# One tower kernel on one core: dense feed-forward and quantised input in one stage, convolution taps read from PSUM, channel blocks innermost

## The edit

- `load_dense` (new) loads the dense weights into `region_a` in a SP list of the attention's block, a stage earlier than before.
- `dense_and_bits` (new) takes the place of `experts`, `bit_weights` and `bit_input`. Unit u is (chunk u // 2, half u % 2), so both halves of a chunk follow each other. PSUM is split: the two `y_ps` of before become one (`combined` is waited for one unit back), and the two banks that this frees take all turning. DVE makes the ternary weights and quantises a chunk after its second half in passes of up to four tiles (`quantize`), with one addition on ACT (`scale_up`). The quantised input is kept already multiplied by its unit, as a high and a low float32r part (`x_high`, `x_low`), and `w1T` becomes float32r.
- `bit_layers` (new) is unrolled. It multiplies the high and the low part (4 matmuls of 512 columns for a block instead of 2), reads the taps straight from PSUM (no `pad`; the outer taps are 127 of 128 positions), and has `h_ps` and `taps` four deep. `act_h` lies in `k.rows` and `k.xT` as [p, row, m] with the eight blocks innermost: SiLU writes with a step of 8 floats (32 bytes), the reduction over m reads in order, POOL multiplies in four pieces of 128 rows, ACT does the first rounding step per piece and DVE the second, and PE loads `q` with a step of 8 bf16 (16 bytes).
- Small tables of layer 0 move into `region_a`.

```diff
+            if rope:
+                @block.sync
+                def _(sp):
+                    load_dense(k, sp)
...
+def load_dense(k, sp):
...
+    for n in range(2):
+        sp.dma_start(w1[:, n], from_w1[:, n]).then_inc(k.load_dense.sem, 16)
+        sp.dma_start(w2[:, n], from_w2[:, n]).then_inc(k.load_dense.sem, 16)
...
+                def second(u):
+                    pe.wait_ge(sig("hidden").sem, sig("hidden").nth(F * u + F - 1))
+                    if u:
+                        pe.wait_ge(sig("combined").sem, sig("combined").nth(u - 1))
+                    for j in range(CHUNK):
                         for f in range(F):
...
+                            last = nc.tensor.matmul(y_ps[:, j], hid[u % 2][:, f, P * j:P * (j + 1)],
+                                                    w2_sb[:, u % 2, f, :], start=(f == 0), stop=(f == F - 1))
...
+                for u in range(UNITS + 1):
+                    if u < UNITS:
+                        first(u)
+                    if u == 1:
+                        weight_means()
+                    if u == 3:
+                        turn_weights(2)
+                        turn_weights(3)
+                    if u >= 4 and u % 2 == 0:
+                        turn_input(CHUNK * (u - 4) // 2 + 2)
+                        turn_input(CHUNK * (u - 4) // 2 + 3)
+                    if u:
+                        second(u - 1)
+                    if u == 2:
+                        turn_weights(0)
+                        turn_weights(1)
+                    if u >= 3 and u % 2:
+                        turn_input(CHUNK * (u - 3) // 2)
+                        turn_input(CHUNK * (u - 3) // 2 + 1)
+                for t in range(TILES - CHUNK, TILES):
+                    turn_input(t)
...
+                def scale_up(c):
+                    act.wait_ge(sig("unit").sem, sig("unit").nth(c))
+                    for j in range(CHUNK):
+                        last = nc.scalar.activation(x[:, c % 2, j], x[:, c % 2, j], ACT.Identity, bias=k.round[:],
+                                                    scale=factor[:, j:j + 1])
+                    last.then_inc(sig("scaled").sem, 1)
+                def keep_high(t):
+                    act.wait_ge(sig("xT").sem, sig("xT").nth(t))
+                    nc.scalar.copy(bits.x_high[:, :, P * t:P * (t + 1)], halves(turn_ps[t % 2])
...
+                def quantize(c):
+                    to = x[:, c % 2]
+                    dve.wait_ge(sig("combined").sem, sig("combined").nth(2 * c + 1))
...
+                    link(last)
+                    link(nc.vector.tensor_reduce(top[:], to, AX_X, ALU.max, apply_absolute_value=True))
+                    link(nc.vector.tensor_scalar(top[:], top[:], 1e-5, None, ALU.max))
+                    link(nc.vector.reciprocal(inv[:], top[:]))
+                    nc.vector.tensor_scalar(factor[:], inv[:], 127.0, None, ALU.mult).then_inc(sig("unit").sem, 1)
+                    link(nc.vector.tensor_scalar(step[:], top[:], 1.0 / 127.0, mean[:, 0:1], ALU.mult, ALU.mult))
+                    dve.wait_ge(sig("scaled").sem, sig("scaled").nth(c))
+                    link(nc.vector.tensor_scalar(to, to, ROUND, 127.0, ALU.subtract, ALU.min))
...
+                def low_part(t):
+                    dve.wait_ge(sig("high").sem, sig("high").nth(t))
+                    at = slice(P * t, P * (t + 1))
+                    nc.vector.tensor_tensor(bits.x_low[:, :, at], halves(turn_ps[t % 2]),
+                                            bits.x_high[:, :, at].bitcast(F32), ALU.subtract).then_inc(sig("low").sem, 1)
...
+        taps = sb("taps", [P, DEEP, CHUNK, S])
+        act_h = [k.rows[:].rearrange("p t d -> p (t d)").rearrange("p (n m) -> p n m", m=CT),
+                 k.xT[:].rearrange("p t n -> p (t n)").rearrange("p (n m) -> p n m", m=CT)]
+        q = sb("q", [P, WIDE, CT], BF16)
...
+                    def op(c):
+                        u = CT * c + m
+                        if u >= DEEP:
+                            pe.wait_ge(sig("taps").sem, sig("taps").nth(u - DEEP))
                         for t in range(KT):
...
+                            for rows in (bits.x_high, bits.x_low):
+                                last = nc.tensor.matmul(h_ps[u % DEEP][:].rearrange("p b s -> p (b s)"),
+                                                        bits.w1T[:, t, P * m:P * (m + 1)],
+                                                        rows[:, t, c * WIDE:(c + 1) * WIDE],
+                                                        start=(t == 0 and rows is bits.x_high),
+                                                        stop=(t == KT - 1 and rows is bits.x_low))
                         last.then_inc(sig("hidden_ps").sem, 1)
                     return op
...
-                            last = nc.tensor.matmul(y_ps[:, j], q[:, m, P * j:P * (j + 1)], w2T[:, m, :],
+                            last = nc.tensor.matmul(y_ps[:, j], q[:, P * j:P * (j + 1), m], bits.w2T[:, m, :],
                                                     start=(m == 0), stop=(m == CT - 1))
-                    last.then_inc(sig("y_ps").sem, 1)
...
+                        if j % 2:
...
+                run([(0, hidden(0)), (0, hidden(1)), (1, turn_highest), (0, hidden(2)), (1, spread_scale), (0, hidden(3)),
+                     (0, hidden(4)), (0, hidden(5)), (0, hidden(6)), (0, hidden(7)), (1, output)])
...
-                        nc.scalar.activation(by_seq(act_h[n][:, m]), taps[m % 2][:], ACT.Silu
+                    def op(c):
+                        u = CT * c + m
+                        act.wait_ge(sig("taps").sem, sig("taps").nth(u))
+                        if c >= 2 and m == 0:
+                            act.wait_ge(sig("rounded").sem, sig("rounded").nth(c - 2))
+                        nc.scalar.activation(by_seq(act_h[c % 2][:, :, m]), taps[:, u % DEEP], ACT.Silu
...
+                def scale_up(i):
+                    def op(c):
+                        act.wait_ge(sig("scaled").sem, sig("scaled").nth(PIECES * c + i))
+                        part = piece(act_h[c % 2], i)
+                        nc.scalar.activation(part, part, ACT.Identity, bias=k.round[:], scale=127.0
+                                             ).then_inc(sig("shifted").sem, 1)
+                    return op
+                run([(0, middle_tap(0)), (0, middle_tap(1)), (0, silu(0)), (0, middle_tap(2)), (0, silu(1)),
+                     (1, keep_scale), (0, middle_tap(3)), (0, silu(2)), (0, middle_tap(4)), (1, scale_up(0)),
+                     (0, silu(3)), (0, middle_tap(5)), (1, scale_up(1)), (0, silu(4)), (0, middle_tap(6)),
+                     (1, scale_up(2)), (0, silu(5)), (1, scale_up(3)), (0, middle_tap(7)), (0, silu(6)), (0, silu(7))])
...
-                    nc.gpsimd.tensor_tensor(act_h[n][:], act_h[n][:], spread(scale_bc[:].unsqueeze(1), [P, CT, WIDE]),
-                                            ALU.mult).then_inc(sig("scaled").sem, 1)
-                run(pool, [(1, scale)])
+                    for i in range(PIECES):
+                        part = piece(act_h[c % 2], i)
+                        nc.gpsimd.tensor_tensor(part, part, spread(scale_bc[:, c % 2, P * i:P * (i + 1)].unsqueeze(2), [P, P, CT]),
+                                                ALU.mult).then_inc(sig("scaled").sem, 1)
...
+                def outer_taps(m):
+                    def op(c):
+                        u = CT * c + m
+                        to, source = taps[:, u % DEEP], h_ps[u % DEEP]
+                        dve.wait_ge(sig("middle_tap").sem, sig("middle_tap").nth(u))
+                        nc.vector.scalar_tensor_tensor(to[:, :, 1:S], source[:, :, 0:S - 1], k.conv_w[:, m, 0:1],
+                                                       to[:, :, 1:S], ALU.mult, ALU.add).then_inc(sig("first_tap").sem, 1)
+                        dve.wait_ge(sig("first_tap").sem, sig("first_tap").nth(u))
+                        nc.vector.scalar_tensor_tensor(to[:, :, 0:S - 1], source[:, :, 1:S], k.conv_w[:, m, 2:3],
+                                                       to[:, :, 0:S - 1], ALU.mult, ALU.add).then_inc(sig("taps").sem, 1)
...
+                def find_highest(c):
+                    dve.wait_ge(sig("hidden").sem, sig("hidden").nth(CT * c + CT - 1))
+                    nc.vector.tensor_reduce(highest[:], act_h[c % 2], AX_X, ALU.max,
+                                            apply_absolute_value=True).then_inc(sig("highest").sem, 1)
+                def round_off(i):
+                    def op(c):
+                        if c and i == 0:
+                            dve.wait_ge(sig("y_ps").sem, sig("y_ps").nth(2 * c - 1))
+                        dve.wait_ge(sig("shifted").sem, sig("shifted").nth(PIECES * c + i))
+                        last = nc.vector.tensor_scalar(piece(q, i), piece(act_h[c % 2], i), ROUND, 127.0, ALU.subtract,
+                                                       ALU.min)
...
```

(14 more changed lines are left out.)

540 lines of the change are left out of this document (236 added, 304 removed).

## The computation

```
h = h + relu(x2 @ W1 + b1) @ W2 + b2            # x2: the normalised rows of the attention
x = layer_norm(h)
xq = clip(round(x * s), -128, 127) / s          # s = 127 / max|x| of the row
w1q, w2q = ternary(w1), ternary(w2)             # -1, 0 or 1 times the mean |w|
y = xq @ w1q.T                                  # 1,024 channels
y = silu(conv1d(y, conv_w, width 3) + conv_b)   # along the 128 positions
h = h + quantise(y) @ w2q.T                     # per row, over the 1,024 channels
```

## Where the time went without the edit

| | us |
|---|---|
| median of 3 runs (2001.06 to 2003.82) | 2002.53 |
| the profiled execution, its own time | 2002.0 |
| its span in the trace | 2000.2 |
| PE busy, over the span | 1283.7 (64%) |
| DVE busy, over the span | 1013.2 (51%) |
| mean granted TensorE clock | 0.789 of full speed |

### Its profile

One profiled execution on the slowest core, in us unless ns is written; L12 is line 12 of the kernel. 1 busy time (PEld: TensorE's weight loads), 2 busy tenths in 40 slices (PEclk: granted clock), 3 DMA queues, 4 the chain that ended last, 5 costly groups with the idle time before them and its releaser, 6 DMA issues. The chain is left out here.

```text
span 2000.2 us, 25102 instructions
## 1 busy us (share of the span) xinstructions
PE 1283.7 (64%) x8940; PEld 897.8 (45%) x8943; DVE 1013.2 (51%) x2342; ACT 436.3 (22%) x920; POOL 474.6 (24%) x715
## 2 busy tenths in 40 slices
PE   4888995089922999499442332582206638886998
PEld 4556774067721677356310111341205526664443
DVE  1685766012226787401588775336206634443786
ACT  0232332011111444222133222221105610000100
POOL 0002210600045443200011112341751145431000
PEclk9898998589975999799755566555659967777899
DMA  3700000244222000200000000000216633310001
GB/s 112 292 0 2 2 2 2 66 136 142 95 69 31 2 2 2 60 26 1 18 0 0 0 0 0 0 0 1 80 40 194 208 111 49 46 33 0 0 0 42
DMA packets 71295, 93.45 MB, mean 47 GB/s; under 512 B 33785, under 2 KB 52896, under 8 KB 69401
## 3 DMA queue, kind: packets, MB, share of 16 engines
q1 hardware_dynamic: 59417, 66.93, 10.2%
q0 software_dynamic: 11776, 25.14, 5.5%
HBM read 58.52 MB, written 41.94 MB: 50 GB/s over the span
## 5 line engine op out<-in xcount | busy, mean ns | idle before, releaser
L1125 POOL DMA_INDIRECT xT<-moe_rows_out,moe_back x96 | 98.3, 1024 | 220.0 <-DMA moe_rows_out<-experts_y 177.4
L2728 PE MATMUL mixture_pair_ps<-region_a,mixture_xT 128*128 128x512 f32 x256 | 122.7, 607 | 0.0
L1116 POOL DMA_INDIRECT moe_rows_in<-rows,moe_to x96 | 93.8, 977 | 85.2 <-POOLq L1031 39.1
L2550 PE MATMUL hyena_a_ps<-hyena_w_taps,hyena_padded 128*128 128x256 f32 x192 | 80.3, 602 | 0.0
L1246 DVE COPY experts_xT<-experts_turn_ps 128x256 f32<-128x256 f32 x40 | 15.7, 421 | 118.1 <-PE experts_turn_ps L1197 118.1
L2690 DVE SCALAR_TENSOR_TENSOR h<-mixture_pair_ps,mixture_share,h 128x256 f32 (+1 forms) x128 | 61.9, 484 | 25.4 <-PE mixture_pair_ps L2728 23.0
L1763 POOL TENSOR_TENSOR bit_layers_hidden<-bit_layers_hidden,bit_layers_scale_bc 128x4096 f32<-128x4096 f32 x4 | 35.2, 8806 | 160.3 <-ACT bit_layers_scale_bc L1749 160.3
L1210 PE MATMUL experts_hidden_ps<-experts_xT,experts_w 128*128 128x320 f32 x256 | 72.4, 442 | 0.6 <-DVE experts_xT L1246 0.6
L1723 PE MATMUL bit_layers_y_ps<-bitlinear_w2T,bit_layers_q 128*128 128x256 bf16 x128 | 23.5, 370 | 76.4 <-DVE bit_layers_q L1816 76.4
L1350 DVE TENSOR_TENSOR h<-experts_y_ps,h 128x256 f32<-128x256 f32 x32 | 11.3, 416 | 119.2 <-PE experts_y_ps L1320 119.2
L2302 PE MATMUL swiglu_x_ps<-const_sb,swiglu_x 128*128 128x128 f32 x128 | 20.7, 290 | 79.1 <-DMA swiglu_x<-moe_rows_in 79.1
(11 more groups left out here) (483 smaller groups left out, 3339.3 us busy)
## 6 DMA issues: line engine op xcount, KB each, us to landing
moe_rows_in<-xT SPq DMA_DIRECT2D x13, 1024.0 KB, 13.9
experts_w<-in_L_ffn_w SPq DMA_DIRECT2D x16, 512.0 KB, 5.5
swiglu_x<-moe_rows_in SPq DMA_DIRECT2D x32, 256.0 KB, 3.2
moe_rows_out<-swiglu_y POOLq DMA_DIRECT2D x32, 256.0 KB, 2.6
swiglu_raw<-in_L_ffn_W SPq DMA_DIRECT2D x96, 64.0 KB, 2.2
experts_x<-moe_rows_in SPq DMA_DIRECT2D x8, 640.0 KB, 6.6
moe_rows_out<-experts_y SPq DMA_DIRECT2D x8, 640.0 KB, 3.7
region_b<-in_L_ffn_w SPq DMA_DIRECT2D x2, 1024.0 KB
```

The source lines that it names most:

```text
L1116: nc.gpsimd.indirect_dma_start(moe.rows_in, bass.IndirectOffsetOnAxis(moe.to[:, j, t:t + 1], axis=0), k.rows[:, t, :], None, bounds_check= ...
L1125: nc.gpsimd.indirect_dma_start(to[:, j], None, moe.rows_out, bass.IndirectOffsetOnAxis(moe.back[:, j, t:t + 1], axis=0), bounds_check=moe. ...
L2550: nc.tensor.matmul(a_ps[n][:, 0:D], padded[:, n, f, j:j + S], w_taps[:, j, f], start=False, stop=(j == 2 and f == KT - 1))
L2728: last = nc.tensor.matmul(pair_ps[q][:], xT[:, n, f], expert_w[:, 2 * q:2 * q + 2, f, :], start=(f == 0), stop=(f == KT - 1))
```

## Measured

Change in run time: -5.7%.

| | before | changed |
|---|---|---|
| median of the runs | 2002.97 us | 1889.72 us (1887.12 to 1890.21, 4 runs) |
| ratio to before | | 0.9433, 95% interval 0.9417 to 0.945 |
| span of the profiled execution | 2000.2 us | 1885.3 us |
| mean granted clock | 0.789 | 0.819 |

The change saves 113 us, where 101 were forecast (1902). First the changed kernel's busy time by stretch, as in the earlier trace rows: the columns are the stretch, its length, then for each engine busy time and instructions, TensorE's granted clock, the mean busy share of the DMA engines, and GB/s. The second line is the dense stage up to its last matmul, the third its tail, the fourth `bit_layers`.

The account below looks back on a forecast made before the run. It took DVE work and waits around it (272 us, PE having room) as the bound. `bit_layers` starting at 978.3 plus 157.6 gave 1135.9 against 1236.3, 100.4 less: 2002.0 - 100.4 = 1901.6, forecast 1902 us, range 1880 to 1930.

Parts of the forecast that it names:

- ring of steps: A later chunk of `bit_layers`: taps, reduction, turn, scale, spread, POOL pieces, roundings and output in sequence, 37.1 us.
- The dense weights' wait: Before the first dense matmul: loading the weights during the attention lets PE start at 837.9, 13.8 us less.
- Turning and rounding behind the dense matmuls: Dense stage: added transposes and a small matmul cost PE 10.5 us; DVE's and ACT's work is hidden.
- The tail: Dense stage after its last `second`: combining, norm, quantising and turning not covered, 16.0 us.
- Chunk 0: Start of `bit_layers`: DVE sets the pace at 1.53 us a block, chunk 1 starts 15.7 us in.
- The period: Later chunks of `bit_layers`: each takes 37.1 us, counted three times; before, about 50.
- rival 3: `bit_layers`: DVE taps still held beside POOL, up to 9.6 us per chunk, 29 in all: 1931 us; chance 0.08.
- The rest: End of `bit_layers`: the third 37.1 us period, then the last chunk's reduction through output and addition, 30.6 us.
- Rival 2: `bit_layers`: strided SiLU writes and output weight loads cost 1.55 times, 20 us more: 1922 us; chance 0.22.
- Rival 4: `bit_layers`: PE stays at 2.4 GHz, roundings slip between pieces, output 3.5, period about 32: 1884 us; chance 0.15.
- Rival 5: Dense stage: PE waits in each unit and falls to 1.2 GHz, 113 us more: 2015 us; chance 0.03.

Follow-up runs that it names:

- Late_weights: Changed kernel with the dense weights' loads put back to the start of the dense stage, behind the quantised weights' loads; median 1900.35 us.
- Silu_flat: Changed kernel where SiLU alone writes its block contiguously (output no longer the reference's); `bit_layers` 148.5 against 152.0 us, median 1878.95 us.
- load_flat: Changed kernel where only PE's weight loads of the output read 128 neighbouring values (output not the reference's); `bit_layers` 152.0 us, median 1890.40 us.
- No_lag: Changed kernel with each dense unit's second matmuls right behind its own first ones; dense stage 150.2 against 135.3 us, median 1905.87 us.
- blocks_outer: Changed kernel with the channel blocks outermost again in the SiLU values, rounded copy and pieces; `bit_layers` 165.3 against 152.0 us, median 1904.17 us.
- two_pieces: Changed kernel with POOL's multiplication, ACT's scale pass and DVE's rounding in two pieces instead of four; `bit_layers` 155.2 us, median 1894.19 us.

## Afterwards

### Why the prediction was right, and where its terms were off

The mechanism was as forecast: the wait for the weights went, the work of DVE moved under the dense matmuls, and a chunk of `bit_layers` follows the ring of steps that the prediction walks through. The sizes were off by 12 us in the changed stages, nearly all in one direction.

**The dense weights' wait.** Predicted 13.8 us; from the attention's last matmul to the first dense one it went from 15.3 to 1.7, 13.5. Late_weights shows it as a cost of its own that does not come back. PE started at 836.46 (predicted 837.9), since the stages before ended 1.7 us earlier, which lies within the spread of that point from trace to trace.

**Turning and rounding behind the dense matmuls.** The mechanism held: clock 0.98, and PE waited visibly only once under the dense matmuls, 1.3 us (the 1.9 for `bits_x_low` in the row below, less 0.6 in the tail). The size of the added PE work was wrong, 119.1 - 113.1 = 6.0 instead of 10.5 us:

```profile
L1384 PE MATMUL dense_turn_ps<-const_sb,region_a 128*128 128x128 f32 x32 | 5.9, 314 | 13.9 <-DVE region_a L1522 12.0 <-DVE bits_x_low L1528 1.9
L1374 PE MATMUL dense_turn_ps<-ident,rows 128*128 128x128 bf16 x32 | 2.1, 219 | 0.0
```

The prediction priced a tile's fp32 transposes at 0.45 us from the row of `L1647`, an fp32 matmul that takes two records. A transpose takes one: these are 32 records for 32 transposes, two a tile. Under the dense matmuls one starts every 0.11 us, so that twelve tiles cost 12 x 0.22 = 2.6 us instead of 5.4. The bf16 ones start every 0.056 us and cost 1.8 instead of 3.5. With the wait of 1.3 and the small matmul this makes 5.9 of the 6.0. (The busy times in the rows are larger, because each group's last record overlaps with what follows.) **The tail** was 16.25 us with the change of stage, predicted 16.8. So `bit_layers` began 64.5 us earlier instead of 58.0: 4.5 from the added work, 1.4 from the start, 0.6 from the tail.

**Chunk 0** was 1.7 us longer than predicted (first tap of chunk 1 19.2 us in, not 17.5): the strided SiLU made ACT the pace, 1.65 us a block instead of 1.53. Silu_flat, with the same tap at 17.3, shows it. (The terms of this sum add up to 15.8, not 15.7.)

**The period**: 35.0 and 36.2 for 37.1, so that chunk 3 had its first tap 71.2 us behind that of chunk 1 instead of 74.2. The reduction, 4.41, was at its low end as taken (4.5). A POOL piece took 2.06 (8.23 for four) for 2.4 and the output 5.0 for 6.1: in the first period the last rounding ended 1.0 us and the output 2.1 us earlier than counted; in the second the output took 6.3. The taps from PSUM were never held beside POOL (0.733 to 0.749 us over all 64), which drops rival 3. The rounding was held, as assumed, but not for a whole piece: 1.43 and 1.02 instead of 0.68 in this period, 1.71 at most, in the last chunk. **The rest**, from chunk 3's first tap to the end, took 61.6 us, predicted 37.1 + 28.8 = 65.9. In all `bit_layers` took 152.0 for 157.6: +1.7, -3.0 and -4.3.

These two blocks are 12 us; the stages behind gave another 2.5 us (112.4 us of gain at the end of `bit_layers`, 114.9 in the span), which nothing here explains.

**Rival 2** had the right rows and the wrong prices. SiLU's write paid even more than its 1.55 times (1.85), and cost 3.6 us, because most SiLUs lie beside other work; the loads of the output, for which it wanted 13.6 us, are hidden (load_flat). The prediction took the strided write at nothing, since it "comes behind its table work"; that reason was wrong, and the term was worth 3.6 us against it, covered by the terms above. **Rival 4** came in part: its roundings between the pieces did, but the output was not at 3.5, the clock of the stage was 0.69 and not full, and the period was not 32. **Rival 5** did not happen: the changed kernel's dense stage has one wait of 1.3 us. No_lag shows its mechanism in small, 1.7 us behind each wait of 2.6 us or more.

What no run isolates: late_weights prices 13.5 of the 64.5 us ahead of `bit_layers`; that the other 51 come from `bit_weights` and `bit_input` going under the dense matmuls is read from the two traces. Of the 48 us in `bit_layers` itself (200.0 to 152.0, from the first matmul to the last addition), blocks_outer prices 13 and two_pieces 3; the pads, the held taps and the deeper buffers were never undone one by one.

The prediction's ring of steps was right, and it showed more than was drawn from it: it counted 37 us for a chunk in which the busiest engine, DVE, has 94.6 / 4 = 24, and said nothing on that gap. Two changes of order took 31 us out of the stage.

### What to carry to other kernels

When a chunk's steps run reduction, scale, multiply, round and matmul through four engines, compare the chunk's period with the busiest engine's work in it; a gap points to a ring of waits, and steps that close it are candidates to move (here the output, one chunk later, behind the next chunk's first blocks, together with the blocks and taps that stood behind the turn and the scale). A layout is paid for where its reader or writer stands in the ring: strided reads in the reduction cost their full time four times, strided writes of SiLU a fifth of theirs. Here 35 us of DVE's work went under a stage in which PE is full and cost PE 6 us with one unit of lag in its list; without the lag the stage was 15 us longer.

### What the runs showed of the hardware that was not expected

- ACT's SiLU of 128 x 512 fp32 takes 0.63 us into contiguous rows, 0.67 with a step of 8 bytes, 1.13 with 16, 1.17 with 32. A scale pass of ACT that reads and writes contiguously, 1024 values, takes 1.10 to 1.17 us in the changed kernel and 1.14 to 1.15 in blocks_outer.
- DVE's absolute maximum over eight values at a step of 2048 bytes takes 7.04 us for 4096 values, over runs of two, four or eight neighbours 4.41.
- POOL's multiplication of 1024 values takes 1.99 us with runs of eight, 2.03 with four and 2.40 with rows of 128 (medians; the longest single ones 2.43, 2.48 and 2.87).
- PE's load of 128 bf16 columns with a step of 16 bytes takes 142 instead of 98 ns at 2.4 GHz, hidden beside a 256-column matmul.
- In no_lag's dense stage PE fell to 1.2 GHz for 3.4 us behind each of two waits of 2.6 and 2.7 us, and stayed at 2.4 GHz through five waits of 0.8 us or less; the mean over 128 us was 0.95.
